# Weights laid out ahead of the launch, a shorter opening, and expert slots renumbered in groups of four tiles

**Trace summary.** How to read it: one execution, slowest core, us unless ns; L and a number is a source line. 1 busy time by engine, 2 the same in 40 slices (tenths; PEclk the granted TensorE clock), 3 DMA queues, 4 the chain that set the end, 5 groups by cost and what they waited for, 6 DMA issues and landing times. The chain is left out here.

```text
span 796.3 us, 11738 instructions
## 1 busy us (share of the span) xinstructions
PE 623.6 (78%) x3638; PEld 395.5 (50%) x3638; DVE 502.1 (63%) x1139; ACT 374.1 (47%) x850; POOL 350.8 (44%) x410
## 2 busy tenths in 40 slices
PE   4305765599979989986898989969896989996781
PEld 2205552499879979875764533213322233443240
DVE  4302879841646294353687968978684788576753
ACT  1400322176886657644367667636464657331000
POOL 4104315603646754757606243731311020967856
PEclk9855795799999999998799999979898999998796
DMA  9672005158878979989778525351515220010011
GB/s 193 147 175 72 0 2 166 60 158 261 271 249 247 286 241 280 299 266 264 245 221 183 93 83 102 76 82 43 83 49 117 39 47 3 3 27 12 15 27 26
DMA packets 96397, 103.80 MB, mean 130 GB/s; under 512 B 16992, under 2 KB 67616, under 8 KB 94800
## 3 DMA queue, kind: packets, MB, share of 16 engines
q1 hardware_dynamic: 90592, 93.54, 44.6%
q0 software_dynamic: 4096, 8.40, 3.4%
q10 hardware_dynamic: 1648, 1.12, 0.8%
HBM read 80.41 MB, written 25.84 MB: 133 GB/s over the span
## 5 line engine op out<-in xcount | busy, mean ns | idle before, releaser
L1228 DVE TENSOR_REDUCE mxs<-PS 128x2 f32<-128x1024 f32 x128 | 151.1, 1220 | 56.4 <-PE PS L1445 55.7
L937 ACT ACTIVATE bufa<-PS 128x512 f32<-128x512 f32 x256 | 134.4, 609 | 83.5 <-PE PS L1460 57.8
L887 ACT ACTIVATE bufb<-PS,bufb 128x128 f32<-128x128 f32 x368 | 103.8, 375 | 78.4 <-PE PS L1411 76.7
L1411 PE MATMUL PS<-bufb 128*128 128x128 f32 x736 | 102.7, 288 | 12.3 <-DMA bufb<-first_weights 9.9
L1411 PEld LDWEIGHTS PS<-bufb 128*128 128x128 f32 x736 | 95.1, 202 | 18.2 <-issue 13.7
L1420 PE MATMUL PS<-bufb 128*128 128x128 f32 x736 | 100.9, 282 | 3.8 <-ACT bufb L887 3.8
L1460 PE MATMUL PS<-stk 108*128 108x512 bf16 x256 | 86.6, 403 | 21.6 <-DMA stk<-mT 10.9
L1420 PEld LDWEIGHTS PS<-bufb 128*128 128x128 f32 x736 | 93.6, 198 | 8.3 <-ACT bufb L887 4.9
L759 POOL DMA_INDIRECT slots_in<-bufb x64 | 64.6, 1009 | 71.6 <-DVE bufb L1174 53.0
L770 POOL DMA_INDIRECT bufb<-slots_out,bufb x64 | 62.1, 971 | 55.5 <-issue 49.9
L1445 PE MATMUL PS<-stk 96*128 96x512 bf16 x256 | 77.5, 395 | 7.1 <-DVE mxs L1228 5.9
(11 more groups left out here) (248 smaller groups left out, 971.5 us busy)
## 6 DMA issues: line engine op xcount, KB each, us to landing
bufb<-first_weights SPq DMA_DIRECT2D x92, 258.0 KB, 3.8
bufb<-second_weights SPq DMA_DIRECT2D x92, 256.0 KB
stk<-split SPq DMA_DIRECT2D x56, 128.0 KB, 7.7
split<-terms SPq DMA_DIRECT2D x8, 768.0 KB, 4.2
bufb<-slots_in SPq DMA_DIRECT2D x20, 256.0 KB, 4.2
slots_out<-bufb SPq DMA_DIRECT2D x20, 256.0 KB, 5.2
stk<-split SPq DMA_DIRECT2D x8, 384.0 KB, 4.9
slots_in<-stk SPq DMA_DIRECT2D x2, 1472.0 KB, 9.2
```

The costliest lines, as they stand in the source:

```text
L887: last = nc.scalar.activation(hs[:, n % HR, fc, :], ps[:, P * fc:P * fc + P], ACT.Gelu_apprx_tanh, bias=w1s[:, n % WR, F + fc:F + fc + 1])
L937: nc.scalar.activation(probs[:, i % PR, j, :], psum("s2", i, j), ACT.Exp, scale=DH1 ** -0.5)\
L1228: nc.vector.tensor_reduce(mxs[:, gr % 2, 2 * j:2 * j + 2, h], psum("s1", i, j).rearrange("p (c n) -> p c n", c=2), axis=AX.X, op=ALU.max)\
L1411: last = nc.tensor.matmul(ps[:, P * fc:P * fc + P], w1s[:, n % WR, P * fc:P * fc + P], xq[:, q % 2, P * x:P * x + P], start=True, stop=True)
```

**Starting point.**

| quantity | before |
|---|---|
| median of three runs | 797.61 us |
| profiled execution: own time, span | 798.08 us, 796.3 us |
| granted TensorE clock, mean | 0.889 of full speed |
| TensorE matmul busy | 623.6 us (78%) |
| VectorE busy | 502.1 us (63%) |
| ScalarE busy | 374.1 us (47%) |
| GpSimd busy | 350.8 us (44%) |
| transfers | 96,397 packets, 103.80 MB |
| packets under 512 B, under 2 KB (cumulative) | 16,992, 67,616 |

**Reference program.**

```python
mod = (_silu(L0_c) @ L0_wmod).reshape(8, 6, 1, -1)          # sa, ca, ga, sb, cb, gb
h = _layernorm(x) * (1 + ca) + sa
x = x + ga * _L0_attn_ref(h, L0_attn_w_qkv, L0_attn_w_proj, L0_attn_b_proj)
h = _layernorm(x) * (1 + cb) + sb
x = x + gb * _L0_ffn_ref(h, ...)      # xn = layernorm(h); top 2 of softmax(xn @ Wg.T); sum of gate * (gelu(xn @ W1 + b1) @ W2 + b2)
mod = (_silu(L1_c) @ L1_wmod).reshape(8, 6, 1, -1)
h = _layernorm(x) * (1 + ca) + sa
x = x + ga * _L1_attn_ref(h, L1_attn_Wq, L1_attn_bq, L1_attn_Wk, L1_attn_bk, L1_attn_Wv, L1_attn_bv, ...)
h = _layernorm(x) * (1 + cb) + sb
x = x + gb * _L1_ffn_ref(h, L1_ffn_gate_w, L1_ffn_expert_w)
```

**Modification.**

- The host hands the weights over already laid out (`laid_out`): turned, with the columns of Wq, Wk and their biases in the kernel's order, and W1, b1 and W2 of an expert in one row per partition. The rearranging transfers of the opening, `pw`, `pb` and the TensorE part of `dw` are gone, and small vectors arrive in one array `cols`.
- The opening's transfers are issued in another order; the slots are zeroed from an area of 1,536 columns in place of one of 128.
- A tile's weights come in one transfer of 4,112 B per partition in place of two of 2,064 and 2,048 B.
- Slots are renumbered: within a group of four tiles, the four rows of a partition lie side by side. `brk` computes the new numbers with five more small VectorE operations per pair; the load and the store of a group move 2,048 B in a row per partition in place of four times 512 B.
- `LENGTH`, `LATENCY`, `URGENCY` and `NEAR` have new numbers, so the order of work on every engine is made anew (tables not shown).

```diff
         def _(eng):
-            for l, k in enumerate(("L0_c", "L1_c")):
-                eng.dma_start(cT[:, l, :], io[k].rearrange("b d -> d b")).then_inc(ld["c"], 16)
...
+                eng.dma_start(tiles(X, pair), io["x"][pair]).then_inc(ldx[pair], 16)
             load_x(0)
             for l, k in enumerate(("L0_wmod", "L1_wmod")):
                 eng.dma_start(wmod[:, l, :], io[k]).then_inc(ld["mod"], 16)
+            eng.dma_start(cols[:, :], io["cols"]).then_inc(ld["cols"], 16)
             for pair in range(1, PAIRS):
                 load_x(pair)
-            eng.dma_start(wgT[:, :], io["L0_ffn_Wg"].rearrange("e d -> d e")).then_inc(ld["wg"], 16)
...
-            eng.dma_start(w1d[:, :, 0:F], io["L0_ffn_W1"]).then_inc(ld["wd"], 16)
-            for c in range(FC):
-                eng.dma_start(w2d[:, :, D * c:D * c + D], io["L0_ffn_W2"][:, P * c:P * c + P, :]).then_inc(ld["wd"], 16)
-                eng.dma_start(w1d[:, :, F + c:F + c + 1], io["L0_ffn_b1"][:, P * c:P * c + P].unsqueeze(2))\
-                   .then_inc(ld["wd"], 16)
             eng.wait_ge(consts, 2)
+            for k in range(2):
+                eng.dma_start(xs[k].rearrange("(p t) d -> p (t d)", p=P).rearrange("p (h n) -> p h n", h=2),
+                              zero.unsqueeze(1).broadcast_to([P, 2, 4 * TG * D // 2])).then_inc(zx, 16)
+            eng.dma_start(stf[:, 4096:5120], io["L1_attn_bv"].unsqueeze(0).broadcast_to([P, 8 * D])).then_inc(ld["v"], 16)
+            eng.dma_start(stf[:, 3072:4096], io["L1_attn_Wv"]).then_inc(ld["v"], 16)
+            eng.dma_start(wqkv1[:, 0:2, :], io["qk"]).then_inc(ld["w1"], 16)
             for t in range(NT):
                 eng.dma_start(b2_blocks[E * t:E * t + E, t, :], io["L0_ffn_b2"]).then_inc(ld["b2"], 16)
-            for k in range(2):
-                eng.dma_start(xs[k].rearrange("(t p) d -> p t d", p=P),
-                              zero.unsqueeze(1).broadcast_to([P, TILES, D])).then_inc(zx, 16)
-            eng.dma_start(gateT[:, :], io["L1_ffn_gate_w"].rearrange("e d -> d e")).then_inc(ld["wg"], 16)
-            for t, k in enumerate("qk"):
-                eng.dma_start(wqk_raw[:, t, :], io["L1_attn_W" + k]).then_inc(ld["w1"], 16)
-                eng.dma_start(bqk_raw[:, t:t + 1], io["L1_attn_b" + k].unsqueeze(1)).then_inc(ld["w1"], 16)
...
-            eng.wait_ge(ld["wd"], 16 * (1 + 2 * FC))
...
-                eng.dma_start(w1s[:, n % WR, :], w1d[bass.ds(e, 1)].rearrange("e p n -> p (e n)")).then_inc(w1_in[n % WR], 16)
-                eng.dma_start(w2s[:, n % WR, :], w2d[bass.ds(e, 1)].rearrange("e p n -> p (e n)")).then_inc(w2_in[n % WR], 16)
+                eng.dma_start(ws[:, n % WR, :], io["experts"][bass.ds(e, 1)].rearrange("e p n -> p (e n)")).then_inc(w_in[n % WR], 16)
...
+        def slot_rows(buf, g, n):
+
+            return buf[4 * P * g:4 * P * (g + 1)].rearrange("(p t) d -> p t d", p=P)[:, 0:n]
...
-                if kind == "pb":
-                    p.wait_ge(ld["w1"], 64)
-                    for t in range(2):
-                        own.count(nc.gpsimd.tensor_copy(wqkv1[:, t, :].rearrange("p (i h) -> p h i", h=H1),
-                                                        wqk_raw[:, t, :].rearrange("p (h i) -> p h i", h=H1)))
-                    nc.gpsimd.tensor_copy(identp.rearrange("p (i h) -> p h i", h=H1),
-                                          identf[:, :].rearrange("p (h i) -> p h i", h=H1)).then_inc(s_wq, 1)
...
-                if kind == "pb":
-                    pe.wait_ge(s_wq, 1)
-                    nc.tensor.matmul(ps[:, 0:2], identp, bqk_raw[:, :], start=True, stop=True).then_inc(s_bq, 1)
...
                 if kind == "bn2":
...
+                    if i == 1:
+                        v.wait_ge(zx, 32)
...
-                    nc.vector.tensor_copy(posi[i], posf).then_inc(b_pos, 1)
+                    own.link(nc.vector.tensor_copy(slot, posf))
+                    own.count(nc.vector.tensor_scalar(row, slot, P - 1, 2, ALU.bitwise_and, ALU.logical_shift_left))
+                    own.count(nc.vector.tensor_scalar(lane, slot, 7, 3, ALU.logical_shift_right, ALU.bitwise_and))
+                    own.link(nc.vector.tensor_scalar(slot, slot, 7 * 4 * P, None, ALU.bitwise_and))
+                    own.link(tt(row, row, lane, ALU.bitwise_or))
+                    tt(posi[i], row, slot, ALU.bitwise_or).then_inc(b_pos, 1)
```

More of the change, by code:

```diff
@@ L31 @@
 WR = 5
-W1ROW, W2ROW = F + FC, FC * D
+W2AT = F + FC
+ROW = W2AT + FC * D
 PR = 2
@@ L57 @@
-    ('DVE', 'fin'): 1.18, ('POOL', 'fin'): 4.79, ('PE', 'dw'): 0.88, ('DVE', 'dw'): 1.22, ('DVE', 'dn1'): 1.6,
-    ('POOL', 'dn1'): 3.39, ('DVE', 'dn2'): 2.3, ('PE', 'dtr'): 1.29, ('ACT', 'dtr'): 1.93, ('PE', 'dlg'): 1.94,
-    ('DVE', 'dlg'): 1.21, ('PE', 'dx'): 1.91, ('DVE', 'dx'): 1.22, ('POOL', 'dx'): 2.6, ('DVE', 'ds'): 2.44,
+    ('PE', 'pc'): 1.85, ('DVE', 'pc'): 0.44, ('PE', 'pm'): 2.2, ('ACT', 'pm'): 1.01, ('DVE', 'pvw'): 2.25,
+    ('POOL', 'pk'): 7.85, ('DVE', 'an1'): 2.44, ('POOL', 'an1'): 1.67, ('DVE', 'an2'): 2.12, ('POOL', 'anx'): 2.87,
@@ new lines @@
+    ('PE', 'atr'): 0.97, ('ACT', 'atr'): 1.93, ('PE', 'aq'): 2.85, ('ACT', 'aq'): 2.39, ('DVE', 'aph'): 1.21,
+    ('PE', 'akv'): 1.73, ('ACT', 'akv'): 1.58, ('DVE', 'apk'): 0.69, ('PE', 'akx'): 2.6, ('DVE', 'akx'): 0.75,
+    ('PE', 'anm'): 1.47, ('DVE', 'anm'): 1.73, ('PE', 'aot'): 1.1, ('ACT', 'aot'): 1.07, ('PE', 'apr'): 2.2,
+    ('DVE', 'apr'): 2.48, ('DVE', 'bn1'): 2.49, ('POOL', 'bn1'): 1.68, ('DVE', 'bn2'): 5.0, ('DVE', 'bn3'): 2.39,
+    ('POOL', 'bn3'): 1.83, ('DVE', 'bn4'): 2.14, ('PE', 'btr'): 0.97, ('ACT', 'btr'): 1.44, ('PE', 'blg'): 1.88,
@@ new lines @@
+    ('DVE', 'blm'): 0.48, ('ACT', 'blg'): 0.26, ('DVE', 'blg'): 4.41, ('PE', 'brk'): 1.91, ('DVE', 'brk'): 3.34,
+    ('POOL', 'bsc'): 4.8, ('DVE', 'bgt'): 0.62, ('PE', 'bgt'): 0.12, ('ACT', 'bgt'): 0.21, ('PE', 'bgb'): 1.94,
+    ('DVE', 'bgb'): 1.13, ('PE', 'bxt'): 0.44, ('ACT', 'bxt'): 0.67, ('SP', 'bw'): 2.1, ('PE', 'bh'): 0.93,
+    ('ACT', 'bh'): 1.14, ('PE', 'by'): 0.93, ('ACT', 'by'): 0.48, ('POOL', 'bga'): 4.78, ('DVE', 'bcm'): 1.05,
+    ('DVE', 'bcb'): 2.44, ('DVE', 'cn1'): 1.55, ('POOL', 'cn1'): 3.42, ('DVE', 'cn2'): 2.6, ('POOL', 'cn2'): 4.79,
@@ new lines @@
+    ('DVE', 'cn3'): 1.55, ('POOL', 'cn3'): 3.42, ('DVE', 'cn4'): 3.0, ('PE', 'ctr'): 0.98, ('ACT', 'ctr'): 1.4,
+    ('PE', 'cpq'): 1.74, ('ACT', 'cpq'): 1.48, ('DVE', 'cpq'): 1.32, ('POOL', 'cpt'): 3.25, ('PE', 'cpv'): 0.89,
+    ('DVE', 'cpv'): 0.69, ('PE', 's1'): 0.45, ('DVE', 'mx'): 1.14, ('DVE', 'msp'): 0.8, ('PE', 'mt'): 0.32,
+    ('ACT', 'mt'): 0.45, ('PE', 's2'): 0.23, ('ACT', 'ex'): 0.49, ('PE', 'pv'): 1.03, ('ACT', 'pvo'): 0.58,
+    ('PE', 'fin'): 1.06, ('DVE', 'fin'): 1.28, ('POOL', 'fin'): 4.81, ('DVE', 'dw'): 1.2, ('DVE', 'dn1'): 1.55,
@@ L60 @@
+    ('POOL', 'dn1'): 3.41, ('DVE', 'dn2'): 3.0, ('PE', 'dtr'): 0.88, ('ACT', 'dtr'): 1.87, ('PE', 'dlg'): 1.92,
+    ('DVE', 'dlg'): 1.21, ('PE', 'dx'): 1.79, ('DVE', 'dx'): 1.23, ('POOL', 'dx'): 2.57,
 }
 LATENCY = {
-    ('ACT', 'mt', 'PE', 's2'): 4.3, ('SP', 'bxl', 'PE', 'bxt'): 5.5, ('SP', 'cst', 'PE', 's1'): 8.5,
+    ('ACT', 'mt', 'PE', 's2'): 5.0, ('SP', 'bxl', 'PE', 'bxt'): 4.5, ('SP', 'cst', 'PE', 's1'): 8.5,
 }
@@ L65 @@
 URGENCY = {
[L66 to L69, removed]
+    'akx': 80, 'an1': -160, 'anx': -10, 'aot': -10, 'apr': 20, 'bcb': -160, 'bgb': -10, 'bgt': 20, 'blg': 10,
+    'bn2': 40, 'bn4': 160, 'brk': 40, 'bw': -20, 'byo': 80, 'ckp': -20, 'cn1': -40, 'cn2': -40, 'cpq': -10, 'cst': -40,
+    'ctr': -10, 'dlg': 10, 'dn1': -10, 'dn2': -160, 'ds': -20, 'dst': -10, 'dx': -10, 'ex': -10, 'fin': 80,
+    'ldv': -160, 'msp': 160, 'mt': 10, 'pm': -160, 'pv': -10, 'pvo': 10, 'pvw': -20,
 }
-NEAR = 0
+NEAR = 0.1
 def plan():
@@ L98, in plan @@
     op(DVE, "pc", 0, 0, .5, of(PE, "pc"), give=("pc", 0, 0))
-    op(PE, "pw", 0, 0, 1.1, take="pair")
-    op(ACT, "pw", 0, 0, .6, of(PE, "pw"), give=("pw", 0, 0))
     for l in range(2):
@@ L109, in plan @@
     op(POOL, "pk", 0, 0, 8.0, ring(True, POOL, "anx"))
-    op(POOL, "pb", 0, 0, 2.0, ring(True, POOL, "anx"))
-    op(PE, "pb", 0, 0, .6, of(POOL, "pb"), take="pair")
-    op(ACT, "pb", 0, 0, .3, of(PE, "pb"), give=("pb", 0, 0))
     def norm(kind, i, *after):
@@ L127, in plan @@
         op(ACT, "atr", i, 0, 2.0, of(PE, "atr", i), of(DVE, "pc"), ring(i, PE, "apr", i - 1), give=("atr", i, 0))
-        op(PE, "aq", i, 0, 1.8, of(ACT, "atr", i), of(ACT, "pw"), take="pair")
+        op(PE, "aq", i, 0, 1.8, of(ACT, "atr", i), take="pair")
         op(ACT, "aq", i, 0, 2.4, of(PE, "aq", i), ring(i, PE, "anm", i - 1, 1), ring(i, DVE, "apk", i - 1, 1), give=("aq", i, 0))
@@ L239, in plan @@
             op(SP, "dl", 0, 0, .6, of(DVE, "bcb", PAIRS - 1))
-            op(PE, "dw", 0, 0, 1.1, of(SP, "dl", lag=6.0), take="pair")
-            op(DVE, "dw", 0, 0, 1.3, of(PE, "dw"), give=("dw", 0, 0))
+            op(DVE, "dw", 0, 0, 1.3, of(SP, "dl", lag=6.0))
         i = p
@@ L362, in build @@
```

(125 more changed lines are left out.)

37 lines of the change are left out of this document (4 added, 33 removed).

**Outcome.** The kernel now needs 5.2% less time.

The kernel after took 753.74 us (median of four runs, 748.74 to 754.93) where the kernel before took 797.0 us beside it (787.7 to 797.65): a ratio of 0.9479, with a 95% interval of 0.9406 to 0.9551. In a second measurement it gave 751.58 us against 793.28 us, a ratio of 0.9449 (0.9386 to 0.9512). So the change is worth 42 to 43 us, and the 754 us that were predicted were met.

What follows compares the result with a forecast made beforehand. The prediction took TensorE to bound the middle and end, with one large hole in the opening. It summed 797.6 - 35 (hole) - 6 (clock) - 4 (transfers) + 1 (VectorE operations) = 753.6 us, predicting 754 us, range 738 to 769.

Steps and rivals of the forecast that it cites:

- About 35 us leave the path: Opening: with `pb` and the rearranging gone, nothing in TensorE's list waits for a late transfer; about 35 us saved.
- 6 us, half of 12 to 13, from a higher TensorE clock behind the hole: The 76 us after the hole: at 0.95 clock the same work takes 12 to 13 us less; half counted, VectorE sharing the path.
- 4 us from larger transfers of weights and slots: Expert stretch: larger transfers can win at most part of 23 us; 4 us counted.
- The 23 us of idle time that I had taken as the ceiling: Expert stretch: TensorE busy 207 of 230 us, transfers at 0.79; larger transfers could win at most part of 23 us.
- 1 us for the added VectorE operations: Ahead of the scatter: five more operations, about 0.17 us each, add some 1 us per pair; 1 us exposed in all.
- TensorE binds the middle and the end: Whole kernel: TensorE bounds its middle and end, while the opening holds one large hole.
- The new order of work I count as nothing: Order of work on the engines: the new order was counted as 0 us in the sum.
- The way to a slower kernel: Order fits the middle worse, expert stage collides with slot zeroing; 230 us stretch grows a sixth, about 800 us; slower: chance 0.02.

**Why the sum came out, and which of its terms did not.**

The main cause of the gain is a hole of 35.7 us in TensorE's work at the start of the kernel before. A small bias multiplication stood in TensorE's fixed list ahead of the first pair's key-value product. It waited for GpSimd, and GpSimd for four loads (Wq, Wk and their biases), the last of which the sync queue issued only at 60.78 us, behind the rearranging of the expert weights. With those loads issued early and nothing else changed, the kernel took 760.16 and 760.61 us in two measurements, 33.1 and 32.5 us less than before, against 42 to 43 us for the whole change.

Point by point, as the prediction had put it:

- **"About 35 us leave the path" with the hole: right, a little too large.** The early loads alone gave 33 us. The first key-value product moved from 64.4 to 30.8 us, as far as VectorE and ScalarE let it, and of these 33.6 us, 32.7 were still there at the end: no later stage gave them back.
- **6 us, half of 12 to 13, from a higher TensorE clock behind the hole: wrong.** The stretch between the first key-value product and the first expert matmul took 96.2 us with the early loads alone against 96.3 us before, and its granted clock was 0.71 of full speed before, 0.72 with the early loads alone and 0.67 after: a mean between the two levels of 1.2 and 2.4 GHz that did not rise when the hole was gone. The failed step took the low clock for an after-effect of the idle time. TensorE still waits for other engines in that stretch (in the kernel after 10.3 us in two waits for VectorE at one line alone). Why the clock is low there stays open: with the early loads alone TensorE was busy in 60.5 of the 96.2 us, yet in only 15.6 of the 30.8 us of the opening, where the granted clock was 1.00. The Trainium skill (TensorE: Matmul & The Clock Gate, "What's actually happening") says that the default state is throttled and that activity releases it. The trace before agrees inside the hole, where 0.50 was granted from 35 to 60 us with TensorE idle, but not at the launch, where the profile shows 1.00 for the first 10 us with TensorE idle too.
- **4 us from larger transfers of weights and slots: not found.** With the slots and the two loads per tile as of old, and without the five added VectorE operations, everything else as after, the kernel took 747.01 us against 751.58 us, with overlapping intervals, where the sum had 3 us more. In the expert stretch the DMA share fell from 0.86 to 0.81, and TensorE was busy 90% of it before (200.77 of 222.3 us) and 91% after (205.63 of 226.2 us). The 23 us of idle time that I had taken as the ceiling were not all the transfers' to give: TensorE waited for a tile's first weights 9.9 us in all before, and still 7.0 us for expert weights after.
- **1 us for the added VectorE operations: not measured by itself.** They take 0.17 us each as priced; the variant just named, which lacks them, does not differ beyond its interval.
- **TensorE binds the middle and the end: not the end.** Behind the last attention matmul TensorE was busy 43.6 of 76.3 us before, and in the kernel after, where TensorE turned the last pair's normalised tokens 27.1 us behind the tail's start in place of 37.0, the tail was 6.7 us shorter.
- **"The new order of work I count as nothing": wrong; the missing 9 us came from it, together with the new program.** The kernel after with the old tables of lengths and urgencies took 765.75 us, 14.2 us more than with the new ones. But the new tables in the old program with early loads took 761.86 us, against 760.61 us with the old ones. So neither the tables nor the new program is faster by itself than the early loads; together they are, by 8.6 us (751.58 against 760.16 us on one chip, with intervals that overlap at their edge; against both mixed pairings the intervals are apart). Single profiles show the pieces. With the new tables the stretch from the first key-value product to the first expert matmul is 7 to 8 us shorter in either program, but the one ahead of it is 4 to 7 us longer, so that the first expert matmul starts 0.7 us earlier in the new program and 4.7 us earlier in the old one. A tail of 76 to 77 us behind the last attention matmul appears only with the old tables in the old program, 69 to 70 us in the three other pairings. In both mixed pairings, though, the softmax attention takes 347.2 and 352.2 us in place of 332.4 to 339.4 us where program and tables belong together, and the gain is gone.
- **The way to a slower kernel did not come, and its sum was off.** An expert stretch of 230 us that grows by a sixth adds 38 us and gives 792 us, not 800; it would have to grow by nearly a fifth to eat the 44 us. It went from 222.3 to 226.2 us in one profile after, and to 219.0 us in the other.

So the predicted 754 us met 753.74 us by luck, with errors that cancel: against the 41.7 us gained on one chip, 9 us too much for clock and transfers less the added operations, 2 us too much for the hole, 8.6 us too little for the order. Why the new tables need the new program is open. The slots and the joined transfers are not needed for it; the turned weights, the missing bias multiplication, the missing turning of weights by TensorE and the new opening were not tried singly.

**What to carry to other kernels.**

When an engine's list is strictly in order, look for a small operation that waits long for a late load: 35.7 us hung here on four loads, two weights of 64 KB and two biases of 512 B, and moving them up recovered 33 us of it, without any new layout. Tables of measured lengths that feed a schedule belonged to one program here: exchanged between two versions of the same kernel they cost 14 us in one and brought nothing in the other, so a change and a re-tuned order have to be judged together and apart. A prediction whose sum fits is no proof of its terms; here only undoing the parts showed which were real.

**What the runs showed of the hardware.**

VectorE operations took several times as long beside some GpSimd operations. In the timeline after, a VectorE operation on 128x8 numbers that takes 0.17 us elsewhere took 1.61 us, and ended with GpSimd's memset (23.04 + 1.79 = 24.83 us against 23.26 + 1.61 = 24.87 us):

```profile
23.04 1.79 POOL L698 MEMSET rest<- 12x2048 bf16 x1
...
23.26 1.61 DVE L961 TENSOR_SCALAR mom<-mom 128x8 f32<-128x8 f32 x1
```

In the tail before, a sum on 128x1024 numbers, which takes 1.23 us at 789.20 us of the same trace, took 3.35 us: it ended at 730.78 us, about its usual length behind the end of GpSimd's sum (729.70 us).

```profile
727.36 2.34 POOL L787 TENSOR_TENSOR wa<-wa,modb 128x1024 f32<-128x1024 f32 x1
727.43 3.35 DVE L1283 TENSOR_TENSOR bufb<-bufb,modb 128x1024 f32<-128x1024 f32 x1 [0.93 <-POOL bufb L797]
```

The Trainium skill (SBUF — State Buffer, "SBUF: two separate sides") describes a port pair that the two engines share and that one of them holds for a whole instruction; both traces agree with it. It bears on the opening: in the kernel after, GpSimd's pattern making runs from 23.0 to 31.5 us, beside the first pair's VectorE work, and TensorE waits 7.2 us there; how much of that wait is the shared port was not measured by itself. The order has a part in it: with the old tables in the new program GpSimd makes the same pattern from 22.5 us on, and the first key-value product starts at 25.2 us.

The second surprise is the cost of issuing. In the kernel before, one transfer of 4 KB in pieces of four bytes between two arrays in the outer memory kept the sync queue for 8.26 us, and the next of its kind for 2.82 us; nothing behind them on that queue was issued, however small. The pieces need not be the whole reason: the 512 KB copies issued between them held the queue 0.82 us the first time and 2.87 to 3.23 us later, and whether the queue was waiting for what had been issued before was not tested.
